# Turning the split x1 one stage later in an attention and feed-forward layer

## The diff under test

`turn_x1` gets lag 7 instead of 6. A run through the blocks of one half then has 11 stages instead of 10; the new last stage has no product. The maxima of the next batch (1, 2, 3) stand in stages 8, 9 and 10 instead of 7, 8 and 9, so still in the last three stages. The products keep their stages.

```diff
-MID_PRODUCTS = (1, 1, 0, 0, 2, 2, 1, 1, 1, 1)
-MID_MAXIMA = (0, 0, 0, 0, 0, 0, 0, 1, 2, 3)
+MID_PRODUCTS = (1, 1, 0, 0, 2, 2, 1, 1, 1, 1, 0)
+MID_MAXIMA = (0, 0, 0, 0, 0, 0, 0, 0, 1, 2, 3)
...
-OUT_STAGES = [("turn_out", 0), ("split_x", 5), ("residual", 3), ("turn_x1", 6), ("times_wo", 2),
+OUT_STAGES = [("turn_out", 0), ("split_x", 5), ("residual", 3), ("turn_x1", 7), ("times_wo", 2),
               ("y_spread", 2), ("add_x", 3), ("y_mean", 2), ("normal", 0), ("scaled", 4), ("turn_back", 1),
               ("x1_spread", 3), ("x1_mean", 3)]
```

## The computation

```python
def reference(x, Wq, bq, Wk, bk, Wv, bv, Wo, bo, w1, w2, w3):
    x = x + layernorm(attention(layernorm(x), Wq, bq, Wk, bk, Wv, bv, Wo, bo))   # x1
    x = x + layernorm(ffn(layernorm(x), w1, w2, w3))
    return x
# attention: rotary embedding rounded to bf16, causal softmax (scaled by 256 ** -0.5 after it), o @ Wo + bo
# ffn: q(w) = clip(round(w / (mean|w| + 1e-8)), -1, 1)
#      (sigmoid(x @ q(w1).T) * (x @ q(w2).T)) @ q(w3).T
```

## Where the time went without the edit

| what | before |
|---|---|
| time, median of 3 runs | 902.91 us (901.02 to 903.39) |
| profiled execution: its own time | 902.52 us |
| its span in the profile | 900.7 us |
| TensorE matmuls busy | 758.1 us, 84% |
| VectorE busy | 648.5 us, 72% |
| ScalarE busy | 501.8 us, 56% |
| GpSimd busy | 277.4 us, 31% |
| mean granted TensorE clock | 0.962 |
| chain that ended last | PE 55%, DVE 15%, issue 13%, ACT 9%, POOL 6% |

### Profiler output for the unedited kernel

The page is one execution under the profiler, slowest core; times in us unless marked ns, Lnnn a source line. Parts: engine busy times, 40 slices in busy tenths (PEclk is TensorE's granted clock), DMA queues, the critical chain, the costliest instruction groups (busy, mean ns, idle before and its releaser), DMA issues.

```text
span 900.7 us, 16953 instructions
## 1 busy us (share of the span) xinstructions
PE 758.1 (84%) x4742; PEld 346.6 (38%) x4742; DVE 648.5 (72%) x1357; ACT 501.8 (56%) x1086; POOL 277.4 (31%) x473
## 2 busy tenths in 40 slices
PE   3669999987796999997877899998779799987875
PEld 2323333443443333353435333344335333333433
DVE  4996789665785788768587778966578678736554
ACT  4417777664333787674352677766443477776341
POOL 2001221213555112114266222121355511124366
PEclk9798999998999999999899999999899999999979
DMA  6130000010003000000000300001000200000001
GB/s 192 35 106 1 2 1 1 2 36 13 1 7 116 22 1 2 1 13 24 13 1 31 114 2 1 1 2 36 13 1 13 82 1 1 2 0 1 1 1 48
DMA packets 19713, 21.24 MB, mean 24 GB/s; under 512 B 2720, under 2 KB 17312, under 8 KB 19616
## 3 DMA queue, kind: packets, MB, share of 16 engines
q1 hardware_dynamic: 19616, 20.06, 7.4%
HBM read 11.67 MB, written 4.19 MB: 18 GB/s over the span
## 4 chain that ended last, share of the span: by engine, by line
PE 55%; DVE 15%; issue 13%; ACT 9%; POOL 6%; DMA 1%; SPq 1%; DVEq 0%; ACTq 0%; POOLq 0%
PE psF L545 15%; PE psA L501 10%; PE psF L522 9%; PE psF L611 7%; DVE pmax L874 6%; ACT probs L721 6%; PE psA L449 4%; PE psX L583 3%; POOL rt L1035 2%; PE psA L504 2%; PE psA L562 2%; POOL outb L1100 1%; DVE z L970 1%; ACT qtb L710 1%; PE psX L455 1%
## 5 line engine op out<-in xcount | busy, mean ns | idle before, releaser
L874 DVE TENSOR_REDUCE pmax<-psA 128x4 f32<-128x512 f32 x576 | 361.1, 682 | 91.4 <-PE psA L504 49.0
L721 ACT ACTIVATE probs<-psF 128x512 f32<-128x512 f32 (+3 forms) x768 | 323.0, 499 | 143.7 <-PE psF L522 142.0
L522 PE MATMUL psF<-qtb,kpad 128*128 128x512 bf16 (+3 forms) x768 | 229.5, 332 | 21.6 <-ACT probs L721 7.4
L501 PE MATMUL psA<-kpad,qta 128*128 128x512 bf16 x576 | 221.6, 392 | 23.6 <-DVE pmax L874 18.1
L1066 POOL TENSOR_SCALAR_AFFINE_SELECT probs<-probs 128x512 f32<-128x512 f32 x128 | 85.9, 671 | 366.8 <-ACT probs L721 366.8
L522 PEld LDWEIGHTS psF<-qtb,kpad 128*128 128x128 bf16 x768 | 73.3, 98 | 123.0 <-ACT probs L721 64.8
L545 PE MATMUL psF<-probs,vones 128*32 128x512 f32 (+3 forms) x1152 | 110.3, 493 | 1.8 <-POOL probs L1066 1.2
L501 PEld LDWEIGHTS psA<-kpad,qta 128*128 128x128 bf16 x576 | 55.1, 98 | 144.5 <-DVE pmax L874 102.4
L1033 POOL TENSOR_SCALAR ve<-mv 128x1 f32<-128x1 f32 (+1 forms) x104 | 21.8, 210 | 175.4 <-DVE mv L920 126.4
L1089 POOL TENSOR_TENSOR probs<-gt,probs 128x512 f16<-128x512 f32 x48 | 55.4, 1155 | 28.1 <-ACT probs L766 28.1
L1035 POOL TENSOR_TENSOR rt<-ve,neghalf 128x1 f32<-128x1 f32 (+1 forms) x104 | 61.0, 587 | 8.7
(11 more groups left out here) (99 smaller groups left out, 863.4 us busy)
## 6 DMA issues: line engine op xcount, KB each, us to landing
x_pre<-in_L_attn_x SPq DMA_DIRECT2D x8, 512.0 KB, 4.4
kpad<-ktall SPq DMA_DIRECT2D x64, 64.0 KB, 2.0
x_res<-in_L_attn_x SPq DMA_DIRECT2D x4, 1024.0 KB, 8.0
out<-outb SPq DMA_DIRECT2D x32, 128.0 KB, 1.7
probs<-in_L_ffn_w SPq DMA_DIRECT2D x2, 640.0 KB, 7.8
probs<-in_L_ffn_w SPq DMA_DIRECT2D x1, 704.0 KB, 8.9
wqkv<-in_L_attn_Wq SPq DMA_DIRECT2D x1, 256.0 KB, 4.7
wo<-in_L_attn_Wo SPq DMA_DIRECT2D x1, 256.0 KB, 8.2
```

What stands on the lines that cost most here:

```text
L501: mm = nc.tensor.matmul(psA[:, bank, :], qta[:, g % 2, qi * P:(qi + 1) * P], kpad[:, g, :, j * P:(j + 1) * P], start=True, stop=(j < qi))
L522: nc.tensor.matmul(psF[:, U % S_BANKS, 0:CH - skip], kpad[:, g, h, j * P:(j + 1) * P], qtb[:, g % 2, c * CH + skip:(c + 1) * CH], start=Tr ...
L721: nc.scalar.activation(probs[:, Q % RING, h, 0:n], psF[:, U % S_BANKS, 0:n], ACT.Exp).then_inc(exp_done, 1)
L874: nc.vector.tensor_reduce(pmax[:, qi, :, j], psA[:, max_bank(g, u, banks)[0], :].rearrange("p (h k) -> p h k", h=GH), AX.X, ALU.max).then_ ...
```

## A guess before measuring

It took the in-order chain of small steps across four engines, and who waits at the turn of x1, as the bound: 902.9 + 2.8 + 0.8 = 906.5 us; predicted 906.3 us, range 900.5 to 909.5.

## Measured

Run time went up by 2.0%.

| what | before | after |
|---|---|---|
| time, median of 4 runs | 903.15 us | 921.79 us (917.44 to 922.23) |
| ratio to before, 95% interval | 1 | 1.0198 (1.0162 to 1.0234) |
| profiled execution: its own time, its span | 902.52, 900.7 us | 921.62, 919.9 us |
| TensorE matmuls busy | 758.1 us, 84% | 759.4 us, 83% |
| VectorE, ScalarE, GpSimd busy | 648.5, 501.8, 277.4 us | 650.1, 502.4, 278.3 us |

What follows compares the result with a forecast made beforehand.

Steps and rivals of the forecast that it cites:

- The side and the mechanism: Slower by over 0.3%, chance 0.52: each ScalarE copy stands behind the next block's split, which waits for xs.
- The sequence of delays: Second half of a batch: turn 6 about 0.5 us later, copy of turn 6 at about 247.5, turn 7 1.1 us later.
- waits little: Second half before the change: turn 6 waits 0.46 us for GpSimd's low part, turn 7 0.35 us for a copy.
- I put 0.7 us on each of four batches: 2.8 us: Second halves: products need the late copy of turn 7, only a few maxima cover it; 0.7 us a batch, 2.8 us.
- The first halves: Among the last scores: turn 2 needs turn 1's copy behind split 3, at 833.6; 0.2 us a batch, 0.8 us.
- The strongest way to the other side: Turn 2's 1.37 us wait largely goes, products hide the second half's delay: 898.5 us; faster by over 0.3%, chance 0.20.

## Looking back

### Why the prediction was wrong

The main cause of the 18.6 us is the order on ScalarE. With the turn of x1 one stage later, the copy of each turned block stands behind the split of the block two further on, and ScalarE works in order, so the copy waits for the scaled x1 of that later block together with its split. TensorE, which needs the copy before it may turn the next block into the same bank, waits for it up to 2.6 us at a time (2.1 us in the first three batches' second halves, where a second half is what follows attention, blocks 4 to 7). With the copies put ahead of the splits in ScalarE's list alone, all else as changed, the kernel took 905.4 us instead of 921.8: 16.4 us came back. Much of it acted through TensorE's clock: with extra matmuls in the waits and the order kept, the kernel took 910.7 us.

- **The side and the mechanism were right.** I forecast a loss because copies get behind splits. The turns' waits for copies rose from 1.8 to 20.8 us over the run, while their waits for GpSimd's low part fell from 17.3 to 5.8 us.
- **The sequence of delays was nearly right at full clock.** I put the turn of block 6 half a us later and the turn of block 7 1.1 us later. Counted from the start of the second half, the turn of block 6 moved from 24.0 to 24.5 us. The turn of block 7 moved from 25.2 to 27.5 us, and with the waits filled so that the clock stayed up, to 26.5 us. That turn 6 "waits little" (0.46 us) was read in a batch whose products had just run at the low clock; in the next batch, at full clock, it waited 1.93 us for GpSimd, so there the later turn had more of a wait to take away than I read.
- **The step that failed: the sum priced the waits alone ("I put 0.7 us on each of four batches: 2.8 us") and had no term for the clock.** I had put that on the second halves. They lost 13.7 us by the trace, 3.9 us in each of the first three and 2.0 us in the last. In the first batch TensorE's waits of 1.2 and 2.1 us were followed by 10 us at a granted clock of 0.50, the 1.2 GHz level, in which four 128x512 products took 1.91 us in place of 1.03. With extra matmuls put into those waits and the late copies left as they were, the kernel took 910.7 us: 11.1 us came back. In the batch where the clock then stayed at 1.00, the second half took 44.3 us, against 46.9 us in the changed kernel and 43.0 before: 2.6 us clock, 1.3 us delay. Taken over to the other two of the first three batches, which do the same work and lost the same, this puts an estimated 7.8 of the 13.7 us on the clock; with the waits filled, those two still had 3.4 us of low clock and got back only 1.0 and 0.8 us. In the last batch the clock was low for about 10 us before and after alike, and how its 2.0 us split is not shown. Even the delay was nearly double my 0.7 us.
- **The first halves were undersized too.** I counted 0.2 us a batch, since the split moves up by a slot and earlier turns lose their waits. With the later turn in the first halves (blocks 0 to 3, among the last scores) alone the kernel took 907.4 us, 4.4 us more than before, or 1.1 us a batch. In the last batch of the changed kernel turn 2 waited 1.41 us for the copy, where it had waited 1.37 us for GpSimd, and turn 1 waited 2.02 us where it had waited 0.35: the earlier turns did not lose their waits but changed what they waited for, and one wait grew. In the first three batches the clock of these stretches was 0.91 before and after, so there the loss (0.5 to 1.2 us a batch) is delay.
- **The strongest way to the other side did not come.** It had turn 2's wait of 1.37 us gone and the second half's delay hidden. Neither held. With the copies put ahead of the splits the first halves did get 4.6 us shorter in sum than before, but in the last batch turn 2 still waited 1.37 us for GpSimd: in two batches the clock stayed at 1.00 in place of 0.91.
- **What the later stage costs by itself is small at full clock:** 0.8 us a batch (43.84 against 43.01 us), in the run with the copies first and the remaining wait filled. That run took 902.7 us, as before; but its filler also took away low-clock time that the kernel before has. Without the filler the later stage is not cheap in the second halves: with the copies first alone they still took 6.8 us more than before, as turn 6 then waited 2.8 us for GpSimd's low part and low clock followed. That this kernel came within 2.4 us of before is a balance of those 6.8 us and the 4.6 us gained in the first halves.

The Trainium skill, in "TensorE: Matmul & The Clock Gate", Part 1 on the clock gate, says that the gate is set "based on how busy the PE has been recently"; in its part on oscillation it describes a kernel whose TensorE waits for an operand's transfer and then starts its next work at half rate. By that rule a wait of TensorE can be paid twice, and the trace of the third batch agrees: 2.6 us of clock on top of 1.3 us of delay.

What stays open is when the clock falls and for how long. Before the change, waits of 1.55, 1.11 and 1.93 us in the second batch's second half left it at 1.00; with the change, waits of 1.78, 1.20 and 2.14 us in the first batch's were followed by 10 us at 0.50. With the later turn in the second halves alone (913.1 us, 10.3 us more than before) the last batch's second half ran at 0.96, in the changed kernel at 0.88, and it took 2.9 us less. What decides this was not tried.

### What to carry to other kernels

When a step gets a later place in a shared order, look at every engine's list and ask what the step's own consumer now stands behind: slack given to one engine can be a blockade on another that works in order. Here the later turn could be had without the blockade by putting the copy ahead of the split, and cost 2.4 us in place of 18.6. Look then at each stretch and not at the total alone: half of the second halves' loss was still there, now as a wait for GpSimd, and the first halves made up for it. Where TensorE's waits grow, look at the granted clock of the stretches behind similar waits in the trace that you have, and price it: before the change, 1.5 and 1.1 us of waits in a row were already followed by 3.4 us of low clock in the first batch, though not in the second.

### What the runs showed of the hardware that I had not expected

More work made the kernel faster: 56 matmuls whose result nobody reads, put into waits, took 11.1 us off the changed kernel. In the first batch's second half the granted clock fell although TensorE had no wait longer than 2.14 us in that stretch and worked in between, and it stayed at 0.50 for 10 us, in which TensorE was fully busy from 247 to 250 us and again from 253 to 255 us. How long it stays low also differs between batches with the same work: before, the second halves of the first and the second batch had the same length, 43.0 us, one at a clock of 0.96 and one at 1.00, so that a short stretch of low clock can also be free where TensorE would have waited: behind it the turn of block 6 waited 0.46 us, and 1.93 us where the clock had stayed up.
